# Denominators of a channel-attention softmax: three key tiles for each GpSimd sum in place of two

### What is the reference?

```python
def _L3_conv_ref(x, Wq, Wk, Wv):
    B, Cc, H, W = x.shape
    N = H * W
    xf = x.reshape(B, Cc, N)
    q = jnp.einsum('oc,bcn->bno', Wq, xf)
    k = jnp.einsum('oc,bcn->bon', Wk, xf)
    v = jnp.einsum('oc,bcn->bon', Wv, xf)
    energy = jnp.einsum('bno,bom->bnm', q, k)
    attn = jax.nn.softmax(energy, axis=-1)
    out = jnp.einsum('bcm,bnm->bcn', v, attn)
    return out.reshape(B, Cc, H, W) + x
```

### What was edited?

GpSimd adds three neighbouring tiles into one sum, with two additions one after the other, the second onto the result of the first. The 25 tiles of a block make 8 sums in place of 12, and the odd last tile is again added to the last of them; so a block has 17 additions in place of 13, and 8 products with ones in place of 12. The sum is multiplied one or two tiles after its last tile, as the new `DENS` tells. A buffer of `p` is free for ScalarE, as far as GpSimd goes, after the first addition for the first two tiles of a sum, and after the second for the third.

```diff
-SUMS = TILES // 2
+SUMS = TILES // 3
+ADDS = 2 * SUMS + 1
-DENS = {5: 0, 6: 1} | {2 * k + 3: k for k in range(2, SUMS - 1)}
+DENS = {5: 0} | {3 * k + 4: k for k in range(1, SUMS - 1)}
+def summed(t):
+
+    return ADDS if t == TILES - 1 else t // 3 * 2 + max(t % 3, 1)
...
                     for kk in range(SUMS):
-                        pool.wait_ge(s_p, t0 + 2 * kk + 2)
+                        sums = psum3[:, kk % RS, :, :]
+                        pool.wait_ge(s_p, t0 + 3 * kk + 2)
                         pool.wait_ge(s_dn, k0 + kk - RS + 1) if b > 0 or kk >= RS else pool.wait_ge(s_dn, k0)
-                        nc.gpsimd.tensor_tensor(psum2[:, kk % RS, :, :], p[:, 2 * kk % RING, :, :], p[:, (2 * kk + 1) % RING, :, :],
-                                                ALU.add).then_inc(s_p2s, 1)
+                        nc.gpsimd.tensor_tensor(sums, p[:, 3 * kk % RING, :, :], p[:, (3 * kk + 1) % RING, :, :], ALU.add).then_inc(s_p3s, 1)
+                        pool.wait_ge(s_p, t0 + 3 * kk + 3)
+                        pool.wait_ge(s_p3s, u0 + 2 * kk + 1)
+                        nc.gpsimd.tensor_tensor(sums, sums, p[:, (3 * kk + 2) % RING, :, :], ALU.add).then_inc(s_p3s, 1)
...
-                        act.wait_ge(s_p2s, (pr * BLOCKS + b1) * (SUMS + 1) + t1 // 2 + 1)
+                        act.wait_ge(s_p3s, (pr * BLOCKS + b1) * ADDS + summed(t1))
...
-                    pe.wait_ge(s_p2s, n0 * (SUMS + 1) + k + (2 if k == SUMS - 1 else 1))
+                    pe.wait_ge(s_p3s, n0 * ADDS + (ADDS if k == SUMS - 1 else 2 * k + 2))
```

More of the change, by code:

```diff
@@ L198, in program @@
         p = sb("p", [128, RING, 2, BQ])
-        psum2 = sb("psum2", [128, RS, 2, BQ])
+        psum3 = sb("psum3", [128, RS, 2, BQ])
         ones32, spread = sb("ones32", [128, 32]), sb("spread", [128, 2, 128])
@@ L223, in program @@
         s_et, s_p, s_av, s_acc, s_rs, s_on, s_res3 = map(sem, ("energy_t", "p", "av", "sums_out", "inverse", "out_normal", "residual3"))
-        s_p2s, s_dn, s_sp = map(sem, ("p_pair_sums", "denominator_mm", "inverse_spread"))
+        s_p3s, s_dn, s_sp = map(sem, ("p_sums", "denominator_mm", "inverse_spread"))
         block = es.enter_context(nc.Block())
@@ L357, in _ @@
                     t0, k0 = (pr * BLOCKS + b) * TILES, (pr * BLOCKS + b) * SUMS
-                    u0 = (pr * BLOCKS + b) * (SUMS + 1)
+                    u0 = (pr * BLOCKS + b) * ADDS
                     for kk in range(SUMS):
-                        pool.wait_ge(s_p, t0 + 2 * kk + 2)
+                        sums = psum3[:, kk % RS, :, :]
+                        pool.wait_ge(s_p, t0 + 3 * kk + 2)
                         pool.wait_ge(s_dn, k0 + kk - RS + 1) if b > 0 or kk >= RS else pool.wait_ge(s_dn, k0)
-                        nc.gpsimd.tensor_tensor(psum2[:, kk % RS, :, :], p[:, 2 * kk % RING, :, :], p[:, (2 * kk + 1) % RING, :, :],
-                                                ALU.add).then_inc(s_p2s, 1)
+                        nc.gpsimd.tensor_tensor(sums, p[:, 3 * kk % RING, :, :], p[:, (3 * kk + 1) % RING, :, :], ALU.add).then_inc(s_p3s, 1)
+                        pool.wait_ge(s_p, t0 + 3 * kk + 3)
+                        pool.wait_ge(s_p3s, u0 + 2 * kk + 1)
+                        nc.gpsimd.tensor_tensor(sums, sums, p[:, (3 * kk + 2) % RING, :, :], ALU.add).then_inc(s_p3s, 1)
                     pool.wait_ge(s_p, t0 + TILES)
-                    pool.wait_ge(s_p2s, u0 + SUMS)
-                    tail = psum2[0:LAST, (SUMS - 1) % RS, :, :]
-                    nc.gpsimd.tensor_tensor(tail, tail, p[0:LAST, (TILES - 1) % RING, :, :], ALU.add).then_inc(s_p2s, 1)
+                    pool.wait_ge(s_p3s, u0 + 2 * SUMS)
+                    tail = psum3[0:LAST, (SUMS - 1) % RS, :, :]
+                    nc.gpsimd.tensor_tensor(tail, tail, p[0:LAST, (TILES - 1) % RING, :, :], ALU.add).then_inc(s_p3s, 1)
         @block.scalar
@@ L810, in denominators @@
                     for r in range(4):
-                        last = mm(ps[32 * r:32 * r + 32, 5, 0:QD], ones32[:, :], psum2[:, k % RS, r // 2, r % 2 * QD:r % 2 * QD + QD],
+                        last = mm(ps[32 * r:32 * r + 32, 5, 0:QD], ones32[:, :], psum3[:, k % RS, r // 2, r % 2 * QD:r % 2 * QD + QD],
                                   start=k == 0, stop=k == SUMS - 1)
```

### Where does the old version spend its time?

The page is one execution under the profiler, slowest core; times in us unless marked ns, Lnnn a source line. Parts: engine busy times, 40 slices in busy tenths (PEclk is TensorE's granted clock), DMA queues, the critical chain, the costliest instruction groups (busy, mean ns, idle before and its releaser), DMA issues.

```text
span 9470.4 us, 272894 instructions
## 1 busy us (share of the span) xinstructions
PE 8157.2 (86%) x109194; PEld 4140.2 (44%) x109194; DVE 5923.9 (63%) x10471; ACT 4797.0 (51%) x6549; POOL 3947.8 (42%) x2198
## 2 busy tenths in 40 slices
PE   5888988889888898888979889798897988979889
PEld 3344444434444354443444434444344453444434
DVE  3756747567475674756747567475665756657466
ACT  4454554545545455454554545545455454554545
POOL 1452534525345253442524425244362543525435
PEclk9998999989999899998999999899998998999989
DMA  0000000000000000000000000000000000000000
GB/s 12 9 9 8 2 14 3 9 8 2 16 2 9 8 2 15 2 9 8 2 15 2 9 8 2 15 2 9 8 2 15 2 9 8 3 14 2 9 1 9
DMA packets 14857, 71.04 MB, mean 8 GB/s; under 512 B 8672, under 2 KB 9408, under 8 KB 9408
## 3 DMA queue, kind: packets, MB, share of 16 engines
q1 hardware_dynamic: 13504, 52.37, 1.5%
HBM read 26.67 MB, written 25.69 MB: 6 GB/s over the span
## 4 chain that ended last, share of the span: by engine, by line
PE 62%; DVE 15%; issue 13%; ACT 7%; POOL 3%; DVEq 0%; ACTq 0%; POOLq 0%
PE ps L800 20%; PE ps L770 13%; PE ps L789 9%; DVE nm L1113 5%; PE ps L811 5%; PE ps L704 2%; PE ps L698 2%; DVE ex L943 2%; DVE nmax L934 2%; ACT k L420 2%; PE ps L736 1%; POOL za L342 1%; PE ps L633 1%; PE ps L606 1%; PE ps L611 1%
## 5 line engine op out<-in xcount | busy, mean ns | idle before, releaser
L1113 DVE TENSOR_REDUCE nm<-ps 112x1 f32<-112x448 f32 x6272 | 3705.0, 622 | 1154.8 <-PE ps L770 1139.0
L362 POOL TENSOR_TENSOR psum<-p 128x896 f32<-128x896 f32 x1344 | 2841.0, 2114 | 2524.9 <-ACT p L545 2512.3
L545 ACT ACTIVATE p<-ps 128x896 f32<-128x896 f32 (+1 forms) x2800 | 2566.8, 917 | 2470.9 <-PE ps L789 2374.8
L770 PE MATMUL ps<-kst,qst 96*32 96x448 bf16 (+1 forms) x25088 | 2477.1, 365 | 278.1 <-DVE nm L1113 238.8
L800 PE MATMUL ps<-p,vt 128*32 128x448 f32 x22400 | 2708.3, 543 | 9.2 <-ACT acc L552 8.9
L789 PE MATMUL ps<-qst,kst 99*32 99x448 bf16 x21952 | 1670.7, 355 | 10.9 <-ACT qst L535 10.9
L770 PEld LDWEIGHTS ps<-kst,qst 96*32 96x32 bf16 (+1 forms) x25088 | 728.2, 93 | 1691.8 <-DVE nm L1113 1329.1
L789 PEld LDWEIGHTS ps<-qst,kst 99*32 99x32 bf16 x21952 | 717.1, 98 | 571.0 <-issue 306.9
L800 PEld LDWEIGHTS ps<-p,vt 128*32 128x32 f32 x22400 | 733.6, 110 | 304.4 <-ACT p L545 102.0
L325 POOL TENSOR_TENSOR ex<-ex,rden 128x784 f32<-128x784 f32 x256 | 414.4, 1641 | 1023.0 <-DVE rden L956 1023.0
L811 PE MATMUL ps<-psum,ones 128*32 128x224 f32 x10752 | 790.8, 352 | 36.9 <-POOL psum L367 36.9
(11 more groups left out here) (186 smaller groups left out, 8276.8 us busy)
## 6 DMA issues: line engine op xcount, KB each, us to landing
x<-in_x SPq DMA_DIRECT2D x16, 1568.0 KB, 6.4
out<-y SPq DMA_DIRECT2D x16, 1568.0 KB, 7.0
vec<-in_qkv_b SPq DMA_DIRECT2D x24, 0.1 KB, 1.5
sel<-in_sel SPq DMA_DIRECT2D x1, 144.0 KB, 2.3
spread<-in_spread SPq DMA_DIRECT2D x1, 128.0 KB, 2.3
wproj<-in_proj_w SPq DMA_DIRECT2D x8, 4.0 KB, 1.7
wfc<-in_fc_w SPq DMA_DIRECT2D x3, 32.0 KB, 2.1
wqk<-in_WqT SPq DMA_DIRECT2D x6, 2.0 KB, 1.9
```

The lines of the kernel that those rows point to most:

```text
L362: nc.gpsimd.tensor_tensor(psum2[:, kk % RS, :, :], p[:, 2 * kk % RING, :, :], p[:, (2 * kk + 1) % RING, :, :], ALU.add).then_inc(s_p2s, 1)
L545: nc.scalar.activation(p[0:m, t % RING, :, :], ps[0:m, bank(b, t):bank(b, t) + 2, 0:BQ], ACT.Exp).then_inc(s_p, 1)
L770: last = mm(ps[r:r + w, 6 + n % 2, 0:EC], qst[0:KP, i, at + r:at + r + w], kst[0:KP, i, e * EC:e * EC + EC], start=True, stop=True)
L1113: v.tensor_reduce(nm2[:, i * QT + j, e:e + 1], ps[0:NT, 6 + n % 2, 0:EC], X_AXIS, ALU.max).then_inc(s_m, 1)
```

### How long did it take before?

| | |
|---|---|
| time, median of 3 runs | 9506.87 us (9461.83 to 9511.85) |
| time of the profiled execution | 9472.2 us |
| span of its trace | 9470.4 us |
| TensorE matmul busy | 8157.2 us (86%) |
| VectorE busy | 5923.9 us (63%) |
| ScalarE busy | 4797.0 us (51%) |
| GpSimd busy | 3947.8 us (42%) |
| granted TensorE clock, mean | 0.935 of full speed |

### What did the forecast say?

TensorE was taken to set the pace. Fewer products gave 146 us at most, 110 us after VectorE's quarter, and zero in the last blocks: 9507 - 110 = 9397 us, predicted as 9400 us, range 9340 to 9490 us.

### Did it help?

The kernel now needs 2.6% more time.

The kernel became slower: 9744.39 us (9704.59 to 9748.08, four runs) against 9495.41 us before (four runs), a ratio of 1.0257 with a 95% interval of 1.0217 to 1.0298. The profiled execution took 9704.59 us, with a span of 9702.8 us, 232 us over that of before. It is the fastest of the four; the other three took about 40 us more at a lower mean clock (0.912 to 0.914 of full speed against 0.921), and where they lost that was not traced.

The account below looks back on a forecast made before the run.

Parts of the forecast that it names:

- nothing else stands in the way: Six blocks of a pair with score chunks: GpSimd's two additions fit into three tiles; 96 blocks give 146 us at most.
- the sum: Forecast total for the whole kernel: 9507 - 110 = 9397 us.
- 110 us of gain: Blocks with score chunks: what is left of 146 us at most after VectorE takes back a quarter.
- 0.38 us for each of four products: TensorE, products with ones: start of one to start of what follows; four removed are 1.5 us a block.
- take back a quarter: Blocks with score chunks: VectorE, the next engine, was estimated to take back a quarter of the gain, leaving 110 us.
- the last block of a pair: 16 blocks without chunks: GpSimd becomes the limit, two additions about 4.2 to 4.3 us; nothing gained, put at zero.
- the ring: Five buffers: the third tile's later release stalls exp, 230 us against 146 us gained, about 9590 us; slower: chance 0.08.

### Why was the prediction wrong?

Forecast were 9400 us (9340 to 9490), measured were 9744.39 us, 2.6% slower than before.

- The main cause. VectorE rounds the maxima of the next block in a chain of five operations of 8 columns, copies and subtractions in SBUF, and in the traces such an operation that meets a GpSimd addition lasts until the addition ends. With three tiles for each sum two additions of 2.12 us stand back to back over this chain. Its second copy takes 1.96 us in place of 0.18, the chain 3.25 us in place of 1.80, TensorE stands still for 1.71 us in place of 0.27, and behind that its granted clock falls to half (a mean of 0.64 over 4.8 us). With all additions kept and only those of one sum moved past the chain the kernel took 9475.62 us, a ratio of 1.0005 to the kernel before; without the move the ratio is 1.0257.
- The step that failed first was that in the six blocks with score chunks nothing else stands in the way, because GpSimd waits between additions and two of them fit into the time of three tiles. They do fit, but the step looked at GpSimd's waits and not at who waits beside it. The five-operation chain was not in the forecast, and what the additions do to it stood at nothing in the sum. It measured about 1.3 us in each of blocks 1 to 5, and 1.5 to 1.7 us more of clock in blocks 1 to 4: with block 0, 218 us in the trace, where 110 us of gain were forecast.
- The Trainium skill, page "SBUF — State Buffer", section "Who interferes with whom", says that a VectorE instruction with two SBUF inputs contends with a GpSimd instruction that reads SBUF, that copies and casts can contend too, and that the one which comes second is blocked until the other is done. The runs here agree: a copy took 1.96 us, a maximum of an SBUF tensor with itself 1.95 us and a subtraction 1.91 us, each to the end of an addition.
- The clock was not in the sum. In the changed kernel blocks 1 to 4 took 50.90 to 51.11 us in the 15 pairs in which the clock fell, and 49.35 to 49.43 in the one in which it did not: 1.5 to 1.7 us in each of 60 blocks are about 100 us. The rest of the 218 us of the blocks, some 115 us, is the wait itself, less what the products gave back: about 1.3 us in blocks 1 to 5, and 0.7 us in block 0. That the clock falls because of the wait is borne out by runs: with a delay ahead of the chain, and all 12 products, it fell in all of blocks 1 to 5, and with the additions moved past the chain in none.
- The Trainium skill, page "TensorE: Matmul & The Clock Gate", section "HAM oscillation — how this bites in real kernels", tells of a kernel in which TensorE's wait for data comes again and again and its clock falls at each. The trace agrees in 60 of the 64 blocks from 1 to 4 (the mean clock of 0.64 behind TensorE's wait of 1.71 us); in block 5 the same wait left the clock at 1.00, so that the wait alone does not decide it.
- The gain was mis-sized as well: 0.38 us for each of four products, 1.5 us in 96 blocks, of which VectorE was to take back a quarter. The 0.38 us are right as a distance (0.39 after), but as a gain only for the one product of the four that stood behind the chain: from the end of the chain to the next block 6.79 us pass in the pair whose clock stayed up, and 7.17 before. The other three stood ahead of the chain and gave nothing: from the first exp of a block to the chain 39.36 us pass, and 39.15 before. With the additions moved out of the way in both kernels, blocks 1 to 4 take 47.77 us with 8 products and with 12. With the second addition cut to one column they took 47.62 us in place of 48.12, but there the chain is 0.33 us shorter too. Two views of the changed kernel show where the products' time went. First TensorE's timeline in a tile with three score chunks (the scores from which VectorE finds the maxima of the next block) and no product:

```profile
2805.20 0.56 PE L779 MATMUL ps<-kst,qst 96*32 96x448 bf16 x8
2805.58 0.56 PE L798 MATMUL ps<-qst,kst 99*32 99x448 bf16 x8
2806.30 0.37 PE L779 MATMUL ps<-kst,qst 96*32 96x448 bf16 x4 [0.16 <-DVE nm L1122]
```

  Two chunks now go out together (x8), and the next must wait for VectorE's maximum, 0.72 us after the scores began in place of 0.38; with a product between the two chunks this wait did not stand there. Such a wait stands four times more in a block than before; each puts the next group off by 0.34 us, 1.4 us together, against 1.1 us for the three products. The waits over the whole kernel, in total us, times and longest:

```profile
PE ps L779 <- DVE nm L1122: 298.9, 1128, 0.8
...
PE ps L789 <- DVE nmp L1163: 197.1, 112, 2.1
```

  TensorE waited for a maximum 765 times before and 1128 times after. The second line is the chain: 197.1 us, against 63.2 us before. So without these three products TensorE waits for VectorE instead: removing them gave nothing back, but it is not what made the kernel slower.
- Right was the last block of a pair: GpSimd takes as long for three tiles as TensorE, and next to nothing was gained or lost there (34.56 us before, 34.50 after). That GpSimd sets it shows with the second addition cut to one column: 33.28 us.
- The way to slower that was named was the ring: the third tile's later release stalls exp, for 9590 us. ScalarE's waits for GpSimd's sums did rise, from 62.9 to 102.6 us over the whole kernel, but those 40 us are too few for the loss, and with some additions moved past the chain, and so later still, the loss was gone. The way was another.

### What carries over to other kernels?

More work for GpSimd is not free because GpSimd idles: look at which short copies and two-input operations of VectorE work in SBUF while it runs, and whether TensorE waits for them. A small operation whose duration differs from place to place (the first copy took 0.18 us in the first pass of each pair and 0.7 to 1.0 us elsewhere, already before the change) is the sign. Here a wait that keeps GpSimd's work off such a chain cost less than the collision (a ratio of 1.0005 in place of 1.0257). And a product taken from TensorE was worth its time only where TensorE did not have to wait for VectorE in its place.

### What was not expected of the hardware?

- An operation of 8 columns, 0.17 us by itself, takes as long as what is left of the addition beside it, up to 2.05 us (a subtraction, with the delay ahead of the chain); writing the copy as an operation with twice the same SBUF input does not avoid it (1.95 us). The final maximum, a reduction from SBUF to SBUF, takes its 0.21 us inside an addition as well as outside.
- The same wait of TensorE brings the clock down in blocks 1 to 4 of 15 pairs, and not in the sixteenth. In that pair block 0 was the longer one, 51.56 us in place of 50.54 to 50.60, with 4.3 us at half speed in place of 2.2; the two pairs that kept their clock with the copies in the other form were the same in this. What decides it was not tried.
- GpSimd's addition over 64 partitions takes 2.09 us, as long as one over 128 (2.10 us); one of a single column takes 0.19 us (on 128 partitions).
